# Shared expert's upward products: one float32 product replaced by three single-rate products

**Trace summary.** The page is one execution under the profiler, slowest core; times in us unless marked ns, Lnnn a source line. Parts: engine busy times, 40 slices in busy tenths (PEclk is TensorE's granted clock), DMA queues, the critical chain, the costliest instruction groups (busy, mean ns, idle before and its releaser), DMA issues.

```text
span 321.0 us, 5875 instructions
## 1 busy us (share of the span) xinstructions
PE 255.6 (80%) x1480; PEld 190.8 (59%) x1480; DVE 200.6 (62%) x831; ACT 148.9 (46%) x423; POOL 153.7 (48%) x221
## 2 busy tenths in 40 slices
PE   6869998777294057999998921994999999999993
PEld 2336666664142024567765700561689999999992
DVE  4699998750799987797686302553445555555551
ACT  1495777433775204475563201111135655555551
POOL 7947774671000001131276773054006777777777
PEclk9998999999778559999999985798799999999999
DMA  8999421113010000000121210124152445545431
GB/s 204 314 334 394 156 56 45 33 33 67 3 49 0 1 0 0 2 2 0 36 68 56 62 52 31 33 67 125 36 130 28 64 61 68 68 58 61 46 30 13
DMA packets 35664, 23.16 MB, mean 72 GB/s; under 512 B 8384, under 2 KB 32960, under 8 KB 35520
## 3 DMA queue, kind: packets, MB, share of 16 engines
q1 hardware_dynamic: 27864, 18.15, 20.0%
q0 software_dynamic: 6496, 4.24, 9.8%
q10 hardware_dynamic: 1272, 0.40, 0.6%
HBM read 14.53 MB, written 8.50 MB: 72 GB/s over the span
## 4 chain that ended last, share of the span: by engine, by line
PE 37%; DVE 16%; POOL 15%; issue 12%; another core or an unknown queue 9%; ACT 6%; DMA 4%; SPq 0%; ACTq 0%; DVEq 0%; POOLq 0%
POOL out L1312 15%; PE bank L977 6%; PE bank L979 5%; PE bank L965 4%; DVE junk L731 3%; PE bank L400 3%; PE bank L829 3%; PE bank L306 2%; DVE R L689 2%; PE bank L308 2%; PE bank L343 2%; PE bank L884 1%; DVE F L667 1%; DVE nl L686 1%
## 5 line engine op out<-in xcount | busy, mean ns | idle before, releaser
L1312 POOL DMA_INDIRECT out<-loan,xs x38 | 58.8, 1548 | 39.7 <-DVE loan L1305 21.1
L174 POOL TENSOR_TENSOR rstds<-ve,half 128x4 f32<-128x4 f32 x24 | 27.2, 1135 | 45.1 <-DVE ve L172 43.7
L956 POOL DMA_INDIRECT routed<-pay,pos_i x32 | 31.5, 986 | 26.2 <-ACT loan L981 15.9
L981 ACT ACTIVATE loan<-bank 128x512 f32<-128x512 f32 (+1 forms) x24 | 14.1, 591 | 59.8 <-remote 28.1
L979 PE MATMUL bank<-xT,w_sh 128*128 128x512 f32 (+1 forms) x48 | 27.1, 650 | 12.7 <-DVE h_ffn L989 12.7
L1257 PE MATMUL bank<-w_sb,h_ffn 128*128 (+1 forms) x228 | 31.8, 275 | 1.4 <-ACT h_ffn L1287 1.4
L977 PE MATMUL bank<-xT,w_sh 128*128 128x512 f32 (+1 forms) x48 | 27.3, 649 | 5.2 <-ACT loan L981 4.5
L1296 DVE TENSOR_TENSOR loan<-bank,loan 128x352 f32<-128x352 f32 x38 | 19.9, 525 | 17.8 <-ACT loan L1276 17.8
L1257 PEld LDWEIGHTS bank<-w_sb,h_ffn 128*128 128x128 f32 (+1 forms) x228 | 28.4, 191 | 2.6 <-issue 1.9
L874 PE MATMUL bank<-w_hi,xs_hi 128*128 x76 | 27.7, 365 | 0.8 <-DVE xr L1081 0.8
L979 PEld LDWEIGHTS bank<-xT,w_sh 128*128 128x128 f32 (+1 forms) x48 | 9.3, 197 | 26.4 <-DVE h_ffn L989 15.7
(11 more groups left out here) (228 smaller groups left out, 643.2 us busy)
## 6 DMA issues: line engine op xcount, KB each, us to landing
xs<-routed SPq DMA_DIRECT2D x38, 65.0 KB
w_sb<-in_w SPq DMA_DIRECT2D x7, 352.0 KB, 8.8
xr<-in_x SPq DMA_DIRECT2D x8, 256.0 KB, 5.5
cn<-in_ctx SPq DMA_DIRECT2D x8, 256.0 KB, 6.2
cT<-in_ctxT SPq DMA_DIRECT2D x8, 256.0 KB, 6.2
out<-xr SPq DMA_DIRECT2D x8, 256.0 KB
w_sb<-in_w SPq DMA_DIRECT2D x8, 192.0 KB, 9.8
dist<-d SPq DMA_DIRECT2D x7, 128.0 KB, 2.0
```

Source lines behind the costliest of these rows:

```text
L174: return pool_done(pool.tensor_tensor(rstds[:, k, s], ve[:, k, s], half[:, s], ALU.pow))
L956: pool.indirect_dma_start(routed, bass.IndirectOffsetOnAxis(ap=pos_i[:, n:n + 1], axis=0), pay[:, n, :], None, bounds_check=TABLE - 1).the ...
L1312: pool.indirect_dma_start(out_rows, bass.IndirectOffsetOnAxis(ap=xs[:, s % XB, ROW - 1:ROW].bitcast(U32), axis=0), y[:, s % 4, :], None, b ...
```

**Timings so far.**

- median of 3 runs: 322.36 us (320.62 to 323.27)
- the profiled execution's own time: 322.28 us
- its span in the trace: 321.0 us
- PE busy: 255.6 us (80%)
- DVE busy: 200.6 us (62%)
- ACT busy: 148.9 us (46%)
- POOL busy: 153.7 us (48%)

**Reference program.**

```
def _swiglu(h, w1, w2, w3):
    return jax.nn.silu(h @ w1.T) * (h @ w3.T) @ w2.T
shared_out = _swiglu(x, sw1, sw2, sw3)            # sw1, sw3: 352 x 128
probs = jax.nn.sigmoid(jnp.clip(x @ router_w.T + routing_bias, -50.0, 50.0))
topk_probs, topk_idx = jax.lax.top_k(probs, 1)    # 7 routed experts, one for each token
for e in range(7):
    y = _swiglu(xf, ew1[e], ew2[e], ew3[e])
    switched = switched + jnp.where(sel == e, p, 0.0)[:, None] * y
return 0.5 / total_weight * shared_out + switched / total_weight
```

**Modification.** The shared expert's weights are divided too, as two more pieces of the list that `high_part` and `low_part` work through, while VectorE follows the path back. `split_x` divides the turned rows of a chunk, ScalarE the high part and VectorE the low one. `up` uses `three`.

```diff
+        sh_hi = sb("sh_hi", [P, 2 * HID], F32R)
+        sh_lo = sb("sh_lo", [P, 2 * HID], F32R)
...
+            PIECES = pieces((raw_flat, hi_flat, lo_flat), 2 * HID, (m_w13, NE))
+            PIECES += pieces((w13_sh, sh_hi, sh_lo), 2 * HID, ({0: m_w13[SH]}, 1))
...
             for i in range(HT2 - 1, 0, -1):
                 after(dve, m)
                 m = dve_done(dve.scalar_tensor_tensor(junk[:, :], odd[:, :], W[:, i + 1:i + 2], dF[:, i, :], ALU.is_le, ALU.mult,
                                                       accum_out=W[:, i:i + 1]))
+                if i % 2 == 0 and 16 < i <= 30:
+                    k = splits + (30 - i) // 2
+                    if k < len(PIECES):
+                        high_part(k)
+                    if splits < k <= len(PIECES):
+                        low_part(k - 1)
                 if i == 16:
                     after(pe, m)
                     keep_busy(16)
...
+        xT_hi = sb("xT_hi", [P, 2, CW], F32R)
+        xT_lo = sb("xT_lo", [P, 2, CW], F32R)
...
+        def split_x(c):
+
+            b, a = c % 2, slice(c * CW, (c + 1) * CW)
+            after(act, old("xT", c), old("up", c - 2))
+            m = mark("xT_hi", c, act_done(act.copy(xT_hi[:, b, :], xT[:, a])))
+            after(dve, m)
+            mark("xT_lo", c, dve_done(dve.tensor_tensor(xT_lo[:, b, :], xT[:, a], xT_hi[:, b, :].bitcast(F32), ALU.subtract)))
...
         def up(c, k):
 
             j, kw = c * KC + k, KW[k]
-            xc = xT[:, c * CW:(c + 1) * CW]
+            b = c % 2
+            xc = xT_hi[:, b, :], xT_lo[:, b, :]
...
-            pe.wait_ge(*old("xT", c))
-            after(pe, m_w13[SH], free.get(("ring", a)))
-            m_a = pe_done(pe.matmul(RING[a][0:kw, :], w13_sh[:, wa], xc, start=True, stop=True))
+            after(pe, old("xT_hi", c), old("xT_lo", c), free.get(("ring", a)))
+            m_a = pe_done(three(RING[a][0:kw, :], (sh_hi[:, wa], sh_lo[:, wa]), xc))
             after(pe, free.get(("ring", u)))
-            m_u = pe_done(pe.matmul(RING[u][0:kw, :], w13_sh[:, wu], xc, start=True, stop=True))
+            m_u = mark("up", c, pe_done(three(RING[u][0:kw, :], (sh_hi[:, wu], sh_lo[:, wu]), xc)))
...
         def shared():
 
             last, m_y = None, None
+            split_x(0)
             for c in range(NC):
...
                 last = m_up
+                if c + 1 < NC:
+                    split_x(c + 1)
                 yield
```

More of the change, by code:

```diff
@@ L627, in program, with pieces, rest_bank @@
             weights = {}
-            def block(k):
-                return slice(k * CW, min((k + 1) * CW, NE * 2 * HID))
-            def high_part(k):
[L634 to L639, removed]
+            def pieces(flats, wide, loads):
+                cuts = [slice(a, min(a + CW, loads[1] * wide)) for a in range(0, loads[1] * wide, CW)]
+                return [tuple(f[:, a] for f in flats) + (loads[0][a.start // wide], loads[0][(a.stop - 1) // wide]) for a in cuts]
+            PIECES = pieces((raw_flat, hi_flat, lo_flat), 2 * HID, (m_w13, NE))
+            PIECES += pieces((w13_sh, sh_hi, sh_lo), 2 * HID, ({0: m_w13[SH]}, 1))
+            def rest_bank(k):
+                return LOW[k % len(LOW)][:, 0:PIECES[k][0].shape[1]]
+            def high_part(k):
+                raw, hi, lo, m1, m2 = PIECES[k]
+                after(act, m1, m2)
+                weights["hi", k] = act_done(act.copy(hi, raw))
+                o = rest_bank(k)
+                after(pe, m1, m2, weights.get(("lo", k - len(LOW))))
+                pe_done(pe.matmul(o, ident[:, :], raw, start=True, stop=False))
                 pe.wait_ge(*weights["hi", k])
-                weights["rest", k] = pe_done(pe.matmul(o, minus_r[:, :], hi_flat[:, a], start=False, stop=True))
+                weights["rest", k] = pe_done(pe.matmul(o, minus_r[:, :], hi, start=False, stop=True))
             def low_part(k):
-                a = block(k)
                 act.wait_ge(*weights["rest", k])
-                weights["lo", k] = act_done(act.copy(lo_flat[:, a], LOW[k % len(LOW)][:, 0:a.stop - a.start]))
+                weights["lo", k] = act_done(act.copy(PIECES[k][2], rest_bank(k)))
             def gates(k):
```

**Effect.** The kernel now needs 2.8% more time.

The kernel took 331.28 us (median of 10 runs, 329.13 to 333.38) against 322.26 us (10 runs) before: a ratio of 1.0278, with a 95% interval of 1.0239 to 1.0316, or 9.0 us slower. The profiled execution took 333.08 us, with a span of 331.8 us.

What follows compares the result with a forecast made beforehand. TensorE was taken to bound the shared expert's stage up to 171.3 us. The terms 2.6 - 1.3 + 1.8 + 1.0 - 0.3 gave 3.8 us less, so 318.6 us, between 310 and 324.

Steps and rivals of the forecast that it cites:

- TensorE bounds the stage: Shared expert, up to 171.3 us: TensorE busy 40.62 of 41.30 us; three single-rate products take 0.70 us instead of 0.86.
- The gain of the products on the path: Shared expert's upward products: 16 before 157 us save 2.6 us, eight after the long wait 1.8, four behind the second 1.0.
- the terms behind the waits: Gains after the two waits on GpSimd: eight products, three of them slow, 1.8 us, then four products, 1.0 us.
- The long wait ends when GpSimd is through with its puts: The chain's 17.86 us wait ends with GpSimd, busy from 157 us on; only savings before 157 us, 2.6 us, move it.
- The first chunk: Start of the shared expert: its rows are divided with nobody working ahead, a 0.64 us cast and 0.69 us subtraction, costing 1.3 us.
- The later divisions: Splits for later chunks: 1.3 us of ScalarE and VectorE time each, of which 0.3 us in all lies on the path.
- The weights' division: Beside VectorE's chain of following the path: it runs on idle engines and costs nothing.
- The way to the other side: Seven 0.69 us subtractions on VectorE delay products and puts by 4.8 us, 3 us of gain remains: 325 us; slower chance 0.13.

**Why the prediction was wrong.**

Forecast were 318.6 us and 310 to 324, with a chance of 0.13 for a kernel more than 1% slower; measured 331.28, 9.0 us slower than before. The main cause of the slowdown is the waiting of TensorE for the divided rows, 8.2 us: the division of a chunk (a cast on ScalarE, then a subtraction on VectorE) was queued behind other work of these engines. With the divisions only moved forward in these queues, the same work took 324.21 us, 7.1 us less, at a ratio of 1.0041 to the kernel before; the same load with no wait for it at all stood at 1.0026.

The steps from the kernel before to the changed one are: three single-rate products without any division, 318.72 us against 322.40 (-3.7); with the divisions done but not waited for, 323.09 (+4.4); with TensorE waiting for them, 331.28 (+8.2). Such steps add up to the whole in any case, and their sizes depend on their order: with all divisions and waits but plain products the kernel took 336.45 us, so under the waits the products give 5.2 us and not 3.7.

- *TensorE bounds the stage, and a product falls from 0.86 to 0.70 us, from 1.71 by 0.32 at the low clock.* Right for the single product: the rows after show 0.23 us each, 0.69 for three, and 1.29 at the low clock (0.42 less, somewhat more than forecast). That TensorE bounds the stage held before (40.62 us busy of 41.30) and no longer after the change (35.05). The Trainium skill, page "TensorE: Matmul & The Clock Gate", section "Wait — 56ns, not 53.3ns?", gives 426.7 ns from start to start for 512 columns on a cold array and 215.7 ns on a warm one. The trace agrees with the first (0.43 us) and has 0.23 us for the second with float32r operands; the measured figure decides.
- *The gain of the products on the path: 2.6 us before the long wait, 1.8 and 1.0 behind it, 5.4 in all.* Too much; the products alone gave 3.7 us. Without any division VectorE went on 2.0 us sooner after the long wait, seen from the first alignment, and between the long and the second wait ScalarE gained another 1.1 us; behind the second wait nothing is seen (13.1 us to the routed experts against 13.2). So the terms behind the waits were the ones sized too large.
- *The long wait ends when GpSimd is through with its puts, and only what is saved before 157 us moves that end.* The first half agrees with the traces in the moment: GpSimd's last put there ended at 195.86 us and VectorE went on at 198.45 before; 203.32 and 206.05 in the changed kernel. In all eight traces read, VectorE goes on 22.8 to 23.1 us after the start of the run of 16 puts, so the end of the wait moves with that start. What holds the engines was not tried. The second half does not fit the trace: that run starts at 175.68 us before, and just ahead of it GpSimd stood for VectorE:

```profile
173.45 1.04 POOL L174 TENSOR_TENSOR rstds<-ve,half 128x4 f32<-128x4 f32 x1 [1.45 <-DVE ve L172]
...
175.68 1.05 POOL L956 DMA_INDIRECT routed<-pay,pos_i  x1 [0.63 <-ACT loan L906]
...
194.89 0.97 POOL L956 DMA_INDIRECT routed<-pay,pos_i  x1 [0.30 <-issue]
```

  So the work up to about 173 us can move it too, 26 products and not 16. That 2.0 us was measured against 2.6 forecast is partly luck. It also means that what is lost up to there goes through to the end of the wait: from the first alignment, the run starts 5.2 us later in the changed kernel (56.81 against 51.60 us), and VectorE goes on 5.4 us later.
- *The first chunk: a cast of 0.64 and a subtraction of 0.69 us, 1.3 us.* **This step failed.** It added durations and left out the queues. The two take 0.61 and 0.68 us, but TensorE stood 4.28 us instead of 0.68, because four distances (1.28 us) came before the cast and a normalisation (1.12 us) before the subtraction. In the wait its granted clock fell to the lower level, 1.2 GHz, for the products behind it (0.53 of full speed from 136.9 to 141.9 us), and twelve matmuls took 5.03 us; with the wait filled by matmuls for nobody they took 2.84. The Trainium skill, page "TensorE: Matmul & The Clock Gate", section "Why this matters for your kernels", warns that an idle gap between bursts of matmuls takes the array back to the slow clock; the trace agrees, with a granted clock of 0.53 behind the gap. With this one chunk left plain the kernel took 327.45 us, 3.8 less.
- *The later divisions are 0.3 us of the path.* **This failed too**, by the same reasoning. "One chunk ahead" in the program was not ahead in time: for one chunk the high part was ready at 179.9 us and the low part, behind a product with the gate and four additions, only at 183.0; behind each of the two waits for GpSimd TensorE found a division still to be done. With the first chunk plain, the kernel was still 4.4 us over the one that divides but does not wait.
- *The weights' division costs nothing.* The trace bears it out where it lies: the 31 steps of following the path start over 9.8 us before (110.6 to 120.4) and 9.9 after (112.8 to 122.7).
- *The way to the other side was VectorE's load, 4.8 us, for 325 us.* The load of ScalarE and VectorE together measured 4.4 us, so the size was near, but most of it came behind the second wait for GpSimd in the trace read, not in the fuller stretch; that the two figures are close is not shown to be more than chance. The 325 us are near the sum of the figures given with them (322.4 + 4.8 - 3 is 324.2, or 325.5 with the first chunk's 1.3). The load was named as a rival to the sum instead of a term of it, and the wait, the larger part, was not named.

**What to carry to other kernels.**

A new producer in front of a full engine costs the time at which its queue reaches it, and not only its own duration: read, for each producer, what the engine has queued ahead of it when its input becomes ready, and place it right there. The first chunk, which has nothing ahead to hide behind, can keep the old form. And look at the wait together with the slow matmuls behind it: at the first chunk, 3.6 us of added waiting and 2.2 us of low clock on the spot, of which leaving that chunk plain gave back 3.8 us in the kernel's time.

**What the runs showed of the hardware.**

- While GpSimd puts rows out in a run of 16 indirect DMAs, one every 1.27 us, VectorE and ScalarE stand for 14 to 18 us in every one of the eight traces read, and VectorE goes on 2.6 to 2.9 us after the end of GpSimd's last put. The length of this wait did not follow the change (17.2 us for VectorE before, 15.8 after); its end followed the start of the run of puts. TensorE, too, slows down in it where it has work left: in the changed kernel its last six matmuls start 0.7 to 1.4 us apart, and nothing in the trace explains their idle time:

```profile
193.82 0.39 PE L891 MATMUL bank<-xT_hi,sh_hi 128*96 128x512 f32 x1 [0.45 <-issue]
...
196.65 0.72 PE L891 MATMUL bank<-xT_hi,sh_hi 128*96 128x512 f32 x1 [1.03 <-issue]
...
198.77 0.58 PE L893 MATMUL bank<-xT_hi,sh_lo 128*96 128x512 f32 x1 [0.81 <-issue]
```

  The cause is open.
- The granted clock of TensorE in the first 20 us differed between executions, with no change of the code there. The windows from 10 to 20 us, of the kernel before and of the changed one:

```profile
10.00:20.00 10.00, 8.37 (x21) 3.77 (x22) 7.38 (x27) 6.11 (x23) 6.75 (x9) 1.00 1.12 320
```

```profile
10.00:20.00 10.00, 8.58 (x17) 3.58 (x16) 7.29 (x26) 4.26 (x9) 6.84 (x9) 0.56 1.13 320
```

At 1.00 the first alignment came at 124.1 us; at 0.75 or 0.76 (four other kernels) at 124.6 to 125.8; at 0.55 or 0.56 (three kernels) at 126.3 to 126.6. The lower this clock, the later the first alignment, but kernels of equal clock still lie 1.3 us apart, so that the clock is the cause of the 2.5 us is likely and not shown. Points in two traces are better compared from a common event behind it.
